# The first part of the taps and sums moved between two frequency steps of a gating stage

## The chip, the cores and the metric

The program runs on one core of a Trainium2 chip, as one launch. The metric is the device time of that launch in microseconds (us). The kernel before took 20391.88 us (median of three runs, 20390.27 to 20393.62).

Five engines work side by side and meet at semaphores: TensorE (PE in the profile; PEld is its weight load), VectorE (DVE), ScalarE (ACT), GpSimd (POOL) and SyncE (SP), which here issues all the DMA copies. Matmul results land in PSUM, everything else lives in SBUF.

## The reference

Two layers act on an image batch of 8 x 1024 channels x 48 x 48. The first (a group norm, a scan per channel chunk, a projection) is not touched by the change. The second is a gate over groups of 32 channels:

```python
x_h = gx.mean(axis=3, keepdims=True); x_w = gx.mean(axis=2, keepdims=True)
hw = jnp.einsum('oc,bcln->boln', w1, cat) + b1[None, :, None, None]
gated = gx * sigmoid(xh_g) * sigmoid(xw_g^T)
x1 = group_norm(gated)                       # per channel, gamma and beta
dw = conv3x3_depthwise(gx, w_dw) + b_dw
x2 = jnp.einsum('oc,bchw->bohw', w_pw, dw) + b_pw
freq_mag = jnp.abs(jnp.fft.rfft2(gx, norm='ortho'))
fmap = _bilinear_resize(freq_mag.mean(axis=-1), h, w)
s1 = softmax(x1.mean(...)); s2 = softmax(x2.mean(...))
wts = jnp.einsum('bc,bchw->bhw', s1, x2) + jnp.einsum('bc,bchw->bhw', s2, x1)
return gx * sigmoid(wts[:, None] + freq_feat)
```

## The kernel before

The gate is the last stage of the launch, `gated_group` (from line 1376). It works on 64 tiles. A tile is 128 channels (four groups of 32) by 2304 pixels. One call of `step` treats four tiles at once, each at another depth of a pipeline: STAT (norm of the input), FREQ (the Fourier transform, the taps), GATE (gating, softmax, the frequency map) and OUT (the selection and the sigmoid). Every engine has its own `step` that lists its work in a fixed order; an engine takes its list from top to bottom and stops at a wait until that is met. Four steps make the body of a loop on each engine, with some steps written out before and after it.

TensorE's list in a step, with the line of each: transposes of the input (L1590, 24 of them), a small bias matmul (L1596), the frequency products along the rows, called y here (L1602, 24 matmuls, each two passes in the trace), a small mean matmul (L1608), the transposes of y (L1615, 24), a small variance matmul (L1621), the taps and the sums (L1631 and L1633, six matmuls each, in three parts called e = 0, 1, 2), a softmax column (L1643), a small product (L1647), the frequency products along the columns, called z here (L1654 and L1656), the frequency map (L1661), the gates (L1666, L1667), a row (L1669) and the selection (L1679, six matmuls, two passes each).

The big results go to `ring`, three PSUM buffers, part e of a group to buffer e. `take` waits until whoever read that buffer's last content is done. The transposes of y wait until all three parts of y have been copied by VectorE (L1794, `y_copied`).

VectorE's list in a step: the row softmax and the gating of the tile (L1763 to L1770), statistics of the next input (L1778), the copies of y (L1794), the spread (L1801 to L1805), statistics of the gated tile (L1810 to L1814), column sums (L1817) and features, the rest of the softmax (L1833 to L1837, `softmax_row`, for which TensorE's L1643 waits), the copies of the three parts of the taps from `ring` into the padded image `up` (L1844), the tail of the norm (L1848 to L1857), the frequency sums (L1862, L1865), the final add (L1873), the map (L1879) and small columns that end at L1895.

`up` has one copy for all tiles. SyncE copies it out with nine DMAs, one per tap, into `v` (L1522), with two waits: the `up` of that tile is whole, and the selection of the step before (L1679) has ended. VectorE may not write the next tile's `up` before those nine copies are complete: that is the wait `shifted(dve, i, f - 1)` ahead of L1844, on the semaphore `taps_shifted`. Ahead of the nine in SyncE's list stand the store of a finished tile (L1530), the load of its residual (L1533) and the load of a new input (L1512), 1152 KB each.

```python
if e == 0:
    shifted(dve, i, f - 1)
```

ScalarE copies the sums from `ring` into `v` (L1939), the transposed y into `yt` (L1921), squares z (L1949) and applies the sigmoids. GpSimd multiplies the gated tile (L1980), the finished tile (L1985), adds the squares (L1977) and normalises the input (L1990).

Of the kernel before, what the change touches and what calls it, by code (L numbers as in the profile page):

```python
# [17 lines left out]
ACT = mybir.ActivationFunctionType  # L18

B, C, H, W = 8, 1024, 48, 48  # L20
# [1345 lines left out]

STAT, FREQ, GATE, OUT, DONE = 3, 2, 1, 0, -1


def gated_group(nc, d):  # L1370

    with ExitStack() as ctx:
# [109 lines left out]
        def two(t):  # L1482
            return t.rearrange("p (a n) -> p a n", a=2)
# [56 lines left out]
        def _(pe):  # L1540
# [13 lines left out]

            before = [()]
            reader = dict(xt="xt_copied", gsum="gsum_copied", y="y_copied", sel="sigmoid_done", yt="yt_copied",
                          u="u_padded", z="z_squared")

            def take(i, e, *users):

                for kind0, k0 in before[0]:
                    wait(pe, reader[kind0], i, k0, e + 1, 3)
                if e == 2:
                    before[0] = users
                return ring[e]

            def shift():
                before[0] = tuple((kind, k - UN) for kind, k in before[0])
                for b in range(2):
                    small_before[b] = (small_before[b][0], small_before[b][1] - UN)  # L1570
# [11 lines left out]

            def step(i, k, on):
                f, g = k + FREQ, k + GATE
                if on(FREQ):
                    wait(pe, "gx_ready", i, f)
                    for e in range(3):
                        dst = take(i, e, ("xt", f))
                        for s in range(8):
                            ins = pe.transpose(dst[0:96, s // 4, s % 4 * P:(s % 4 + 1) * P],  # L1590
                                               gx[f % UN][:, (8 * e + s) * 96:(8 * e + s + 1) * 96], ident[:])
                        ins.then_inc(S["xt_filled"], 1)
                if on(OUT):
                    wait(pe, "gated_bias", i, k)
                    take_small(0, "bias", i, k)
                    pe.matmul(bias_ps, ones4[:], s2c[:], start=True, stop=True).then_inc(S["bias_filled"], 1)  # L1596
                if on(FREQ):
                    for e in range(3):
                        dst = take(i, e, ("y", f))
                        wait(pe, "xt_copied", i, f, e + 1, 3)  # L1600
                        for s in range(8):
                            ins = pe.matmul(dst[:, s // 4, s % 4 * 96:(s % 4 + 1) * 96], xt[:, (8 * e + s) * P:(8 * e + s + 1) * P],  # L1602
                                            dft_w[:], start=True, stop=True)
                        ins.then_inc(S["y_filled"], 1)
                if on(STAT):
                    wait(pe, "tile_stats", i, k + STAT)
                    take_small(0, "mean", i, k + STAT)
                    pe.matmul(mean_ps, group[:], mv[:, 0:1], start=True, stop=True).then_inc(S["mean_averaged"], 1)  # L1608
                if on(FREQ):
                    for e in range(3):  # L1610
                        dst = take(i, e, ("yt", f))
                        wait(pe, "y_copied", i, f, per=3)
                        for s in range(8):
                            q = 8 * e + s
                            ins = pe.transpose(dst[0:96, s // 4, s % 4 * P:(s % 4 + 1) * P],  # L1615
                                               y[:, q, :, :].rearrange("p h r -> p (h r)"), ident[:])
                        ins.then_inc(S["yt_filled"], 1)
                if on(STAT):
                    wait(pe, "spread_ready", i, k + STAT)
                    take_small(1, "var", i, k + STAT)  # L1620
                    pe.matmul(var_ps, group[:], spread[:], start=True, stop=True).then_inc(S["var_averaged"], 1)  # L1621

                users = (("u", f),) * on(FREQ) + (("gsum", k),) * on(OUT)
                if on(OUT):
                    wait(pe, "gated_weights", i, k)
                for e in range(3 if users else 0):
                    dst = take(i, e, *users)
                    for a in range(2):
                        t = e * LC + a * HB
                        if on(FREQ):  # L1630
                            taps_in = pe.matmul(dst[0:TAPS * G, a, 0:HB], lhs_u[:], gx[f % UN][:, t:t + HB], start=True, stop=True)  # L1631
                        if on(OUT):
                            gated_in = pe.matmul(dst[64:64 + G, a, 0:HB], lhs_g[:], gated[k % 2][:, t:t + HB], start=True,  # L1633
                                                 stop=True, tile_position=(0, 64))
                    if on(FREQ):
                        taps_in.then_inc(S["u_filled"], 1)
                    if on(OUT):
                        gated_in.then_inc(S["gsum_filled"], 1)
                if on(GATE):

                    wait(pe, "softmax_row", i, g)
                    take_small(1, "softmax", i, g)
                    pe.matmul(s2_ps, srow_t[:], ident[0:1, 0:1], start=True, stop=True).then_inc(S["softmax_filled"], 1)  # L1643
                if on(FREQ):
# [3 lines left out]
                    for e in range(3):  # L1648
                        dst = take(i, e, ("z", f))
                        wait(pe, "yt_copied", i, f, min(3, e + 2), 3)  # L1650
# [19 lines left out]
                if on(OUT):  # L1670
                    for e in range(3):
                        dst = take(i, e, ("sel", k))
                        if e == 0:
# [13 lines left out]
        def _(dve):  # L1687
# [67 lines left out]
            def image(t):  # L1755
                return t.rearrange("p (h w) -> p h w", w=W)

            def step(i, k, on):
                s_, f, g = k + STAT, k + FREQ, k + GATE
# [37 lines left out]
                if on(STAT):  # L1797
# [7 lines left out]
                    dve.scalar_tensor_tensor(out=spread[:], in0=diff[:], scalar=diff[:], in1=mv[:, 1:2], op0=ALU.mult,  # L1805
                                             op1=ALU.add).then_inc(S["spread_ready"], 1)
                if on(GATE):
                    wait(dve, "gated_ready", i, g)
# [29 lines left out]
                if on(FREQ):  # L1838
                    for e in range(3):
# [3 lines left out]
                        dst = up[:].rearrange("p (h w) -> p h w", w=WP)[:, 1 + 16 * e:17 + 16 * e, 1:1 + W]  # L1843
                        dve.tensor_copy(dst.rearrange("p (a h) w -> p a h w", a=2),  # L1844
                                        ring[e][0:TAPS * G, :, 0:HB].rearrange("p a (h w) -> p a h w", w=W)).then_inc(S["u_padded"], 1)
# [54 lines left out]
        def _(act):  # L1900
# [6 lines left out]
            act.wait_ge(s_setd, SETUP_OPS)  # L1907

            def step(i, k, on):
                s_, f, g = k + STAT, k + FREQ, k + GATE  # L1910
# [4 lines left out]
                if on(GATE):  # L1915
                    wait(act, "row_shifted", i, g)
                    act.activation(srow_t[:], srow_t[:], ACT.Exp).then_inc(S["row_exp"], 1)
                if on(FREQ):
# [14 lines left out]
                if on(OUT):  # L1933
                    for e in range(3):
                        wait(act, "gsum_filled", i, k, e + 1, 3)
                        if e == 0:
                            wait(act, "sel_filled", i, k - 2, per=3)
                        dst = v[k % 2][64:64 + G, :].rearrange("p (h w) -> p h w", w=WP)[:, 16 * e:16 * e + 16, 0:W]
                        act.activation(dst.rearrange("p (a h) w -> p a h w", a=2),  # L1939
                                       ring[e][64:64 + G, :, 0:HB].rearrange("p a (h w) -> p a h w", w=W), ACT.Identity  # L1940
                                       ).then_inc(S["gsum_copied"], 1)
                if on(FREQ):
# [155 lines left out]
```

## Time and profile before

| | us |
|---|---|
| median of three runs | 20391.88 |
| the profiled execution | 20389.5 |
| its span | 20387.3 |
| first transposes of the gate stage (L1590) start at | 18086.5 |

TensorE's clock has two levels, 2.4 GHz (shown as 1.00) and 1.2 GHz (0.50). The share that was granted stands with each stretch as PEclk. In the trace rows below, the first number is the start in us from the span's start, the second the duration; "idle before" is how long the engine sat still before that row and what ended the wait. Rows that follow each other on one line of the code are merged, with their count at the end.

### The profile page before, as it was taken

The numbers are of one execution on the slowest core, as the hardware profiler recorded it, in microseconds if no ns is written. First come the engines' busy times: TensorE is split into PE (matmuls) and PEld (weight loads), VectorE is DVE, ScalarE is ACT, GpSimd is POOL, SyncE is SP. The second block draws the span as 40 slices with busy tenths as digits, with TensorE's granted clock in tenths as the row PEclk, the third lists the DMA queues.
The fourth block names the chain that finished last, engine by engine and source line by source line (L and its number), as shares of the span: only waits on it lengthen the run. The fifth ranks groups of instructions, "written<-read, shape, count | busy, mean of one in ns | idle before, by whom it ended". The sixth has DMA issues, their size and how long they took to land. (4 is left out here: it accounts for less than half of the span.)

```text
span 20387.3 us, 236366 instructions
## 1 busy us (share of the span) xinstructions
PE 15358.2 (75%) x59692; PEld 5858.8 (29%) x59692; DVE 17600.0 (86%) x14540; ACT 11469.0 (56%) x16181; POOL 15970.1 (78%) x5612
## 2 busy tenths in 40 slices
PE   6666777667777767677777777677777799989999
PEld 3211111111111111111111111111111455556666
DVE  5499999999999999999999999999999422258888
ACT  7666666666666666666666666666666211135555
POOL 4499999999999999999999999999999433324444
PEclk8766666666666666666666666666666899999999
DMA  5477777777777777777777777777777333323323
GB/s 208 148 177 175 179 177 175 179 177 174 179 177 175 179 177 175 179 177 175 178 177 178 177 174 179 178 174 179 177 174 178 116 112 111 111 83 117 110 110 112
DMA packets 1458824, 3295.80 MB, mean 162 GB/s; under 512 B 297201, under 2 KB 520196, under 8 KB 1430532
## 3 DMA queue, kind: packets, MB, share of 16 engines
q1 hardware_dynamic: 1457412, 3279.78, 62.3%
q8 instruction: 544, 8.91, 0.2%
q14 instruction: 868, 7.11, 0.1%
HBM read 2555.89 MB, written 700.71 MB: 160 GB/s over the span
## 5 line engine op out<-in xcount | busy, mean ns | idle before, releaser
L662 POOL TENSOR_TENSOR dbu<-du,bb 128x1536 f32<-128x1536 f32 x3072 | 10538.7, 3444 | 1022.9 <-DVE h L766 1002.6
L766 DVE TENSOR_TENSOR_SCAN h<-psum_da,dbu 128x768 f32<-128x768 f32 (+1 forms) x6144 | 10475.0, 1740 | 194.4 <-ACT psum_da L572 167.0
L572 ACT ACTIVATE psum_da<-delta,a_neg 128x768 f32<-128x768 f32 x6144 | 5516.7, 903 | 5006.9 <-DVE h L766 4954.3
L773 DVE TENSOR_TENSOR h<-h,psum_c 128x1536 f32<-128x1536 f32 x2304 | 3974.7, 1725 | 1.0 <-PE psum_c L409 1.0
L426 PE MATMUL psum_y<-h,fold 128*32 128x384 f32 x24576 | 3666.7, 708 | 1.3 <-DVE h L773 1.1
L409 PE MATMUL psum_c<-parts,pick 96*128 96x384 bf16 x2304 | 998.0, 433 | 3266.4 <-DVE h L773 3265.2
L670 POOL TENSOR_TENSOR h<-h,cb 128x1536 f32<-128x1536 f32 x768 | 2439.7, 3177 | 0.0
L1241 PE MATMUL proj_psum<-proj_y,proj_w 128*128 128x384 f32 x6144 | 1991.9, 487 | 17.2 <-ACT proj_y L1317 17.2
L409 PEld LDWEIGHTS psum_c<-parts,pick 96*128 96x128 bf16 x2304 | 233.1, 101 | 5565.6 <-DVE h L773 5471.7
L417 PE MATMUL psum_y<-u,diag_d 128*128 128x384 f32 x1536 | 1112.9, 879 | 531.3 <-DVE z L781 531.3
L1284 DVE SCALAR_TENSOR_TENSOR proj_xin<-proj_psum,proj_bias,proj_xin 128x768 f32<-128x768 f32 x192 | 195.3, 1017 | 1524.9 <-PE proj_psum L1241 1524.9
L1241 PEld LDWEIGHTS proj_psum<-proj_y,proj_w 128*128 128x128 f32 x6144 | 1168.6, 190 | 833.5 <-issue 20.8
L1346 POOL TENSOR_TENSOR proj_y<-proj_y,proj_rstd 128x768 f32<-128x768 f32 x192 | 340.8, 1817 | 1343.4 <-ACT proj_rstd L1314 1343.4
L386 PE MATMUL psum_w<-xs,w_z 64*128 64x512 f32 (+1 forms) x1280 | 1169.1, 1013 | 40.5 <-DVE delta L752 25.5
L393 PE MATMUL psum_w<-u,w_step 128*128 128x384 f32 x1536 | 1072.7, 794 | 0.0
L426 PEld LDWEIGHTS psum_y<-h,fold 128*32 128x32 f32 x24576 | 689.9, 134 | 1189.3 <-issue 1186.6
L1308 ACT ACTIVATE proj_sq<-proj_y 128x768 f32<-128x768 f32 x192 | 158.1, 841 | 1240.4 <-DVE proj_y L1263 871.4
L382 PE MATMUL psum_w<-xs,w_conv_a 128*128 128x512 f32 (+1 forms) x1280 | 746.1, 667 | 115.1 <-ACT ym L579 92.1
L417 PEld LDWEIGHTS psum_y<-u,diag_d 128*128 128x128 f32 x1536 | 446.9, 321 | 1276.0 <-DVE z L781 1045.3
L434 PE MATMUL psum_w<-z,w_out 128*64 128x384 f32 x1536 | 539.2, 797 | 337.1 <-DVE delta L752 336.0
L1989 POOL TENSOR_TENSOR gate_norm_in<-gate_rstd,gate_nb 128x1 f32<-128x1 f32 x64 | 12.1, 190 | 995.8 <-DVE gate_nb L1857 995.8
L639 POOL TENSOR_TENSOR du<-delta,u 128x768 f32<-128x768 f32 x384 | 696.7, 1814 | 69.5 <-DVE delta L752 69.5
(240 smaller groups left out, 19975.4 us busy)
## 6 DMA issues: line engine op xcount, KB each, us to landing
delta<-delta_spill SPq DMA_DIRECT2D x1536, 384.0 KB, 7.0
du<-delta_spill SPq DMA_DIRECT2D x1536, 384.0 KB, 12.5
bb<-bc_spill SPq DMA_DIRECT2D x6144, 96.0 KB, 2.5
delta_spill<-delta SPq DMA_DIRECT2D x384, 384.0 KB, 2.9
delta_spill<-du SPq DMA_DIRECT2D x384, 384.0 KB, 3.2
cb<-bc_spill SPq DMA_DIRECT2D x1536, 96.0 KB, 2.5
xs<-normed_input SPq DMA_DIRECT2D x640, 192.0 KB, 3.3
norm_x<-in_x SPq DMA_DIRECT2D x192, 384.0 KB, 6.2
```

The source lines that it names most:

```text
L382: pe.matmul(w, w_conv_a[:], xs[j][:, 3 + s.start:3 + s.stop], start=True, stop=False)
L386: pe.matmul(psum_w[:, 0:s.stop - s.start], w_z[:], xs[j][0:DM, 3 + s.start:3 + s.stop], start=True, stop=True).then_inc(s_fill, 1)
L393: pe.matmul(w, w_step[:], u[j][:, q * HB:(q + 1) * HB], start=False, stop=True).then_inc(s_fill, 1)
L409: pe.matmul(psum_c[:, 0:HB], pick[:, (g - 1) * P:g * P], parts[:, t:t + HB], start=True, stop=True).then_inc(s_c, 1)
L417: pe.matmul(psum_y[:, a, 0:HB], diag_d[:], u[j][:, t:t + HB], start=True, stop=False)
L426: ins = pe.matmul(psum_y[32 * b:32 * b + 32, a, 0:HB], fold[:], h[:, g * DB + b, a * HB:(a + 1) * HB], start=False, stop=(g == DB - 1), ti ...
L572: act.activation(psum_da[k % DA_RING][:, 1:LC + 1], delta4[k // DS % 2][:, b, :], ACT.Exp, scale=a_neg[:, g * DB + b:g * DB + b + 1]).then ...
L662: pool.tensor_tensor(dbu[k // 2 % DBU_RING][:, :, 1:LC + 1], du4[k // DS % 2][:, b:b + 2, :], spread(bb[g][:], 2, LC), ALU.mult).then_inc( ...
L670: pool.tensor_tensor(h[:, b:b + 2, 0:LC], h[:, b:b + 2, 1:LC + 1], spread(cb[:], 2, LC), ALU.mult).then_inc(s_pmul, 1)
L766: dve.tensor_tensor_scan(hk[:, t:LC + 1], psum_da[k % DA_RING][:, t:LC + 1], dbu[k // 2 % DBU_RING][:, k % 2, t:LC + 1], 0.0, ALU.mult, AL ...
L773: dve.tensor_tensor(h[:, g * DB:(g + 1) * DB, t:t + HB], h[:, g * DB:(g + 1) * DB, t + 1:t + 1 + HB], spread(psum_c[:, 0:HB], DB, HB), ALU ...
L1241: ins = pe.matmul(psum[q % 2][:, a, 0:HB], w[:, k, m * P:(m + 1) * P], y[e % TRIO][k][:, a * HB:(a + 1) * HB], start=(k == 0), stop=(k == ...
```

## The change

TensorE makes part e = 0 of the taps and sums before the transposes of y, not after them; parts 1 and 2 stay where they were. So that part 0 can keep ring buffer 0, the transposes of y now go to the buffers in the order 1, 2, 0, and `take` remembers the readers of each buffer by itself. VectorE's copy of taps part 0 moves from behind the softmax row to right behind the spread, and takes its two waits along. ScalarE copies sums part 0 ahead of the transposed y. Nothing is added or left out: each engine does the same instructions, in another order.

```diff
+YT_AT = (1, 2, 0)
...
-            def take(i, e, *users):
+            def take(i, r, *users):
-                for kind0, k0 in before[0]:
-                    wait(pe, reader[kind0], i, k0, e + 1, 3)
-                if e == 2:
-                    before[0] = users
-                return ring[e]
+                for kind0, k0, n0 in before[r]:
+                    wait(pe, reader[kind0], i, k0, n0, 3)
+                before[r] = users
+                return ring[r]
...
+                taps_and_sums(i, k, on, 0)
                 if on(FREQ):
                     for e in range(3):
-                        dst = take(i, e, ("yt", f))
+                        dst = take(i, YT_AT[e], ("yt", f, e + 1))
                         wait(pe, "y_copied", i, f, per=3)
...
+                for e in (1, 2):
+                    taps_and_sums(i, k, on, e)
...
+            def pad(i, f, e):
+                wait(dve, "u_filled", i, f, e + 1, 3)
+                if e == 0:
+                    shifted(dve, i, f - 1)
+                dst = up[:].rearrange("p (h w) -> p h w", w=WP)[:, 1 + 16 * e:17 + 16 * e, 1:1 + W]
+                dve.tensor_copy(dst.rearrange("p (a h) w -> p a h w", a=2),
+                                ring[e][0:TAPS * G, :, 0:HB].rearrange("p a (h w) -> p a h w", w=W)).then_inc(S["u_padded"], 1)
...
                     dve.scalar_tensor_tensor(out=spread[:], in0=diff[:], scalar=diff[:], in1=mv[:, 1:2], op0=ALU.mult,
                                              op1=ALU.add).then_inc(S["spread_ready"], 1)
+                if on(FREQ):
+                    pad(i, f, 0)
                 if on(GATE):
                     wait(dve, "gated_ready", i, g)
...
                 if on(FREQ):
-                    for e in range(3):
-                        wait(dve, "u_filled", i, f, e + 1, 3)
-                        if e == 0:
-                            shifted(dve, i, f - 1)
...
+                    for e in (1, 2):
+                        pad(i, f, e)
...
+                if on(OUT):
+                    copy_sums(i, k, 0)
                 if on(FREQ):
                     for e in range(3):
                         wait(act, "yt_filled", i, f, e + 1, 3)
-                        act.activation(two(yt[:, e * 1024:(e + 1) * 1024]), ring[e][0:96, :, :], ACT.Identity).then_inc(S["yt_copied"], 1)
+                        act.activation(two(yt[:, e * 1024:(e + 1) * 1024]), ring[YT_AT[e]][0:96, :, :], ACT.Identity).then_inc(S["yt_copied"], 1)
```

TensorE, one step of the loop body, from the mean matmul to the variance matmul, in the kernel before (semaphores that share a number with an older stage are printed under the older name):

```order
L1608 MATMUL gate_small<-gate_mv,gate_group 128x1 [waits norm0_group_rstd,gate_tile_stats]
L1615 MATMUL gate_ring<-gate_ident,gate_y 96x128 [waits gate_y_copied]
L1615 MATMUL gate_ring<-gate_ident,gate_y 96x128 x7
L1615 MATMUL gate_ring<-gate_ident,gate_y 96x128 [waits gate_y_copied]
L1615 MATMUL gate_ring<-gate_ident,gate_y 96x128 x7
L1615 MATMUL gate_ring<-gate_ident,gate_y 96x128 [waits gate_y_copied]
L1615 MATMUL gate_ring<-gate_ident,gate_y 96x128 x7
L1621 MATMUL gate_small<-gate_spread,gate_group 128x1 [waits gate_row_shifted,gate_spread_ready]
```

The same place of TensorE's list in the changed kernel (L1595 and L1597 are the taps and the sums, L1637 the transposes of y):

```order
L1629 MATMUL gate_small<-gate_mv,gate_group 128x1 [waits norm0_group_rstd,gate_tile_stats]
L1595 MATMUL gate_ring<-gate_gx,gate_lhs_u 36x384 [waits gate_y_copied,norm0_centred]
L1597 MATMUL gate_ring<-gate_gated,gate_lhs_g 4x384
L1595 MATMUL gate_ring<-gate_gx,gate_lhs_u 36x384
L1597 MATMUL gate_ring<-gate_gated,gate_lhs_g 4x384
L1637 MATMUL gate_ring<-gate_ident,gate_y 96x128 [waits gate_y_copied]
...
L1455 REGISTER_ALU [waits gate_u_padded]
L1637 MATMUL gate_ring<-gate_ident,gate_y 96x128 [waits gate_y_copied,gate_gsum_copied]
L1637 MATMUL gate_ring<-gate_ident,gate_y 96x128 x7
L1643 MATMUL gate_small<-gate_spread,gate_group 128x1 [waits gate_row_shifted,gate_spread_ready]
```

Four matmuls now stand ahead of the transposes, and the last third of the transposes waits for `u_padded`, VectorE's copy of taps part 0.

VectorE, the same step in the kernel before, from the spread to the copies into `up` (`out_filled` is the printed name of `taps_shifted`, the nine DMA copies of the tile before):

```order
L1805 SCALAR_TENSOR_TENSOR gate_spread<-gate_diff,gate_mv 128x1 [waits gate_var_averaged,gate_mean_read]
L1810 BN_STATS gate_gstats<-gate_gated 128x6 [waits gate_gated_ready]
...
L1817 TENSOR_REDUCE gate_cols<-gate_gx 128x48
...
L1837 TENSOR_TENSOR gate_srow_t<-gate_srow_t,gate_srec 1x128 [waits gate_row_inverse]
L1463 REGISTER_ALU [waits gate_u_filled]
L1844 COPY gate_up<-gate_ring 36x16x48 [waits out_filled]
L1844 COPY gate_up<-gate_ring 36x16x48 [waits gate_u_filled] x2
```

And in the changed kernel (L1822 is the spread, L1772 the copies into `up`, L1856 the end of the softmax row):

```order
L1822 SCALAR_TENSOR_TENSOR gate_spread<-gate_diff,gate_mv 128x1 [waits gate_var_averaged,gate_mean_read]
L1464 REGISTER_ALU [waits gate_u_filled]
L1772 COPY gate_up<-gate_ring 36x16x48 [waits out_filled]
L1829 BN_STATS gate_gstats<-gate_gated 128x6 [waits gate_gated_ready]
...
L1836 TENSOR_REDUCE gate_cols<-gate_gx 128x48
...
L1856 TENSOR_TENSOR gate_srow_t<-gate_srow_t,gate_srec 1x128 [waits gate_row_inverse]
L1772 COPY gate_up<-gate_ring 36x16x48 [waits gate_u_filled] x2
```

One copy, with the wait for the nine DMA copies, moved ahead of the statistics, the column sums and the softmax row; two copies stayed.

## Rows read from the trace of the kernel before

**Rows 1.** The page's slices: granted TensorE clock in 40 equal parts of the span.
```profile
PEclk8766666666666666666666666666666899999999
```
**Rows 2.** Three consecutive steps: start:end, length, busy time of each engine, PEclk, DMA.
```profile
19387.66:19420.88 33.22, 31.92 (x198) 21.80 (x199) 31.24 (x57) 19.32 (x24) 15.48 (x6) 1.00 0.32 118
19420.88:19455.44 34.56, 33.48 (x199) 23.19 (x198) 31.07 (x56) 19.41 (x24) 14.57 (x6) 0.95 0.32 116
19455.44:19496.62 41.18, 37.68 (x201) 27.11 (x200) 30.34 (x58) 19.64 (x24) 15.85 (x6) 0.83 0.27 98
```
**Rows 3.** TensorE in the first of these steps.
```profile
19387.52 5.58 PE L1602 MATMUL gate_ring<-gate_dft_w,gate_xt 96*128 96x96 f32 x48
...
19394.30 2.80 PE L1615 MATMUL gate_ring<-gate_ident,gate_y 128*96 128x128 f32 x24 [1.06 <-DVE gate_y L1794]
...
19406.17 0.38 PE L1643 MATMUL gate_small<-gate_ident,gate_srow_t 1*128 1x1 f32 x2
...
19407.13 5.27 PE L1656 MATMUL gate_ring<-gate_dft_h,gate_yt 96*128 96x96 f32 x46
...
19413.87 4.27 PE L1679 MATMUL gate_ring<-gate_v,gate_sel 68*128 68x400 f32 x12
```
**Rows 4.** VectorE in the same step.
```profile
19394.32 2.34 DVE L1805 SCALAR_TENSOR_TENSOR gate_spread<-gate_diff,gate_mv 128x1 f32<-128x1 f32 x1
...
19404.90 0.28 DVE L1837 TENSOR_TENSOR gate_srow_t<-gate_srow_t,gate_srec 1x128 f32<-1x128 f32 x1
19405.11 2.67 DVE L1844 COPY gate_up<-gate_ring 36x768 f32<-36x768 f32 x3
```
**Rows 5.** GpSimd in the same step.
```profile
19391.56 5.08 POOL L1985 TENSOR_TENSOR gate_out<-gate_out,gate_gx 128x2304 f32<-128x2304 f32 x1
```
**Rows 6.** SyncE's issues of the nine copies of `up`, this step and the next.
```profile
19385.03 7.05 SPq L1522 DMA_DIRECT2D gate_v<-gate_up  x9
...
19418.26 6.01 SPq L1522 DMA_DIRECT2D gate_v<-gate_up  x9
```
**Rows 7.** Stretches of 1 us: VectorE busy, PEclk, DMA share, GB/s.
```profile
19396.00:19397.00 1.00, 1.00 (x2) 1.00 0.16 67
19397.00:19398.00 1.00, 1.00 (x4) 1.00 0.02 10
...
19430.00:19431.00 1.00, 1.00 (x3) 0.50 0.14 58
19431.00:19432.00 1.00, 1.00 (x3) 0.91 0.00 0
```
**Rows 8.** The page's DMA issues: the map's store, KB, median us to landing.
```profile
frequency_map<-gate_fmap SPq DMA_DIRECT2D x64, 36.0 KB, 1.6
```
**Rows 9.** Stretches of TensorE: busy time, PEclk, DMA share, GB/s.
```profile
19427.50:19431.50 4.00, 3.97 (x22) 0.57 0.16 65
19394.20:19397.20 3.00, 2.90 (x27) 1.00 0.20 80
...
19459.80:19463.00 3.20, 3.13 (x15) 0.50 0.53 188
...
19468.30:19470.30 2.00, 1.88 (x9) 0.50 0.00 0
```
**Rows 10.** TensorE at a turn of the loop.
```profile
19459.87 7.34 PE L1602 MATMUL gate_ring<-gate_dft_w,gate_xt 96*128 96x96 f32 x33 [2.54 <-issue]
...
19468.42 4.60 PE L1615 MATMUL gate_ring<-gate_ident,gate_y 128*96 128x128 f32 x24 [0.94 <-DVE gate_y L1794]
```
**Rows 11.** The chain that ended last, near its end: start, us, what.
```profile
20349.17 8.31 PE gate_ring L1679 x12
```
**Rows 12.** All runs of L1656: durations in ns, min/median/max.
```profile
L1656 PE MATMUL gate_ring<-gate_dft_h,gate_yt x2944: 246/275/275, 18104.9 to 20327.4; 96*128 96x96 f32 x197
```
**Rows 13.** L1602: TensorE's and its weight load's idle time until an issue (us, times).
```profile
  issue: 60.8, 26
```
**Rows 14.** A long stretch of the stage, columns as in the first windows.
```profile
18423.98:20100.77 1676.79, 1597.63 (x9261) 1110.56 (x9261) 1456.46 (x2633) 914.21 (x1083) 718.18 (x236) 0.94 0.30 112
```

More of the change, by code:

```diff
@@ L1581, in take_small @@
                 small_before[bank] = (kind, k)
[L1583 to L1586, printed above, removed]
-                    for e in range(3):
[L1588 to L1610, printed above, removed]
-                        dst = take(i, e, ("yt", f))
[L1612 to L1624, printed above, removed]
@@ L1625, in step, with taps_and_sums @@
+            def taps_and_sums(i, k, on, e):
+                f = k + FREQ
+                users = (("u", f, e + 1),) * on(FREQ) + (("gsum", k, e + 1),) * on(OUT)
+                if on(OUT) and e == 0:
                     wait(pe, "gated_weights", i, k)
-                for e in range(3 if users else 0):
+                if users:
                     dst = take(i, e, *users)
@@ L1638, in step @@
                         gated_in.then_inc(S["gsum_filled"], 1)
+            def step(i, k, on):
+                f, g = k + FREQ, k + GATE
+                if on(FREQ):
+                    wait(pe, "gx_ready", i, f)
+                    for e in range(3):
+                        dst = take(i, e, ("xt", f, e + 1))
+                        for s in range(8):
+                            ins = pe.transpose(dst[0:96, s // 4, s % 4 * P:(s % 4 + 1) * P],
+                                               gx[f % UN][:, (8 * e + s) * 96:(8 * e + s + 1) * 96], ident[:])
+                        ins.then_inc(S["xt_filled"], 1)
+                if on(OUT):
+                    wait(pe, "gated_bias", i, k)
+                    take_small(0, "bias", i, k)
+                    pe.matmul(bias_ps, ones4[:], s2c[:], start=True, stop=True).then_inc(S["bias_filled"], 1)
+                if on(FREQ):
+                    for e in range(3):
+                        dst = take(i, e, ("y", f, e + 1))
+                        wait(pe, "xt_copied", i, f, e + 1, 3)
+                        for s in range(8):
+                            ins = pe.matmul(dst[:, s // 4, s % 4 * 96:(s % 4 + 1) * 96], xt[:, (8 * e + s) * P:(8 * e + s + 1) * P],
+                                            dft_w[:], start=True, stop=True)
+                        ins.then_inc(S["y_filled"], 1)
+                if on(STAT):
+                    wait(pe, "tile_stats", i, k + STAT)
+                    take_small(0, "mean", i, k + STAT)
+                    pe.matmul(mean_ps, group[:], mv[:, 0:1], start=True, stop=True).then_inc(S["mean_averaged"], 1)
+                taps_and_sums(i, k, on, 0)
+                if on(FREQ):
+                    for e in range(3):
+                        dst = take(i, YT_AT[e], ("yt", f, e + 1))
+                        wait(pe, "y_copied", i, f, per=3)
+                        for s in range(8):
+                            q = 8 * e + s
+                            ins = pe.transpose(dst[0:96, s // 4, s % 4 * P:(s % 4 + 1) * P],
+                                               y[:, q, :, :].rearrange("p h r -> p (h r)"), ident[:])
+                        ins.then_inc(S["yt_filled"], 1)
+                if on(STAT):
+                    wait(pe, "spread_ready", i, k + STAT)
+                    take_small(1, "var", i, k + STAT)
+                    pe.matmul(var_ps, group[:], spread[:], start=True, stop=True).then_inc(S["var_averaged"], 1)
+                for e in (1, 2):
+                    taps_and_sums(i, k, on, e)
@@ L1648, in step @@
                     for e in range(3):
-                        dst = take(i, e, ("z", f))
+                        dst = take(i, e, ("z", f, e + 1))
                         wait(pe, "yt_copied", i, f, min(3, e + 2), 3)
@@ L1671, in step @@
                     for e in range(3):
-                        dst = take(i, e, ("sel", k))
+                        dst = take(i, e, ("sel", k, e + 1))
                         if e == 0:
@@ L1933, in step @@
                 if on(OUT):
[L1934 to L1941, printed above, removed]
+                    for e in (1, 2):
+                        copy_sums(i, k, e)
                 if on(FREQ):
```

19 lines of the change are left out of this document (13 added, 6 removed).

## The prediction

> **What bounds the kernel now.** The page's slices place the change: the gate stage is the last tenth of the span, where the clock digits stand at 9 [rows 1]; nothing before it moves. There I read the windows of three consecutive steps, one tile each: 33.22, 34.56 and 41.18 us, TensorE busy nearly throughout [rows 2]. They differ in the clock: 1.00, 0.95, 0.83. The timeline of TensorE in the first step shows what the change aims at: before the transposes of y (L1615) it sits idle for 1.06 us, waiting for VectorE's last copy of y [rows 3]. In some steps this idle costs more than itself: the transposes then run at 0.57 of the clock, and the step is 34.56 us instead of 33.22 [rows 2, 9]. So the gap is worth 1.06 us in a plain step, and 1.3 us more where the clock falls.
>
> VectorE's row for the same step says that it is a second bound: busy for 31.24 of 33.22 us [rows 2]. After the last copy of y it is stopped in the spread (L1805), 2.34 us for a one-column operation, up to 19396.66; GpSimd's L1985 ends at 19396.64 [rows 4, 5]. From there VectorE works without a break to the end of the softmax row (L1837) at 19405.18, 8.52 us [rows 4], and TensorE's L1643 needs that row. It starts at 19406.17 [rows 3], so VectorE is ahead there by 0.99 us. That is all the slack there is: less than the gap that the change takes away.
>
> A plain step: the long stretch holds 47 steps (9261 matmul passes, some 197 recorded in each) in 1676.8 us [rows 14, 2], 12 of them, one in four, with a turn of the loop. With 41 us for those, the other 35 take 33.85 on average; I use 33.9. The 26 waits for an issue count TensorE and its weight load separately: 13 turns [rows 13]. So of 64 steps 51 are plain.
>
> **The change, part by part.** TensorE: four matmuls of part 0 move into the gap, in the same number and shape. The 1.06 us before L1615 go. By itself TensorE would then reach the softmax column (L1643) 1.06 us earlier.
>
> VectorE: one of three copies of the taps, 0.9 us (2.67 for three, L1844 in [rows 4]), now stands before the statistics, the column sums and the softmax row. Without any wait the row is ready 0.9 us later, at 19406.1, and TensorE, earlier by 1.06, stands idle before L1643. The gap has moved; a plain step of 33.2 us stays one.
>
> But the copy brings its wait along, and what it waits for is late. SyncE issues the nine copies of `up` from 19385.03 on, behind 1152 KB loads [rows 6]; DMA packets flow until about 19397.1, 12.1 us after the first issue, and in the next step until about 19430.9, 12.7 us after 19418.26 [rows 6, 7]. No DMA is issued behind them there, so the end of the traffic is their end. In the kernel before, the wait stood at 19405.11 [rows 4], 8 us later, and cost nothing. Now it stands at 19396.66. The trace does not show when the completion is counted. From below: at the last packets, 12.1 us after the first issue. From above: the map's store, small and alone, takes 1.6 us from issue to landing [rows 8], so 12.7 + 1.6 = 14.3. I take 13.4, midway between the mean of the two packet ends, 12.4, and 14.3: in the step shown VectorE waits from 19396.66 to 19398.43, 1.8 us. The Trainium skill bears on this (DMA: Bandwidth & Descriptors, section Anatomy of one DMA): a fixed 2 us or so per DMA is mostly spent after the last byte, until the semaphore is written. By the Trainium skill's figure completion would be near 14.4 us and a step 36.1 us, an estimate close to my upper bound; no row here shows the tail of these copies by itself.
>
> Behind the waiting copy VectorE holds the statistics, sums and softmax row; TensorE waits for them at L1643 and, new, for the copy at the last third of the transposes. The step is then a ring through three engines, from first issue to first issue: completion 13.4, start 0.1, copy 0.9, VectorE to the softmax row 8.52 [rows 4], start 0.1, TensorE from L1643 at 19406.17 over z to the end of the selection and the next first issue at 19418.26, 12.09 [rows 3, 6]. Sum 35.1 us; with the bounds 33.8 and 36.0. No slack is left in it. Against 33.9: +1.2 us (-0.1 to +2.1), over 51 steps +61 us (-5 to +107).
>
> Steps with a turn of the loop: after the stall in L1602 TensorE is late and the wait is long met, so the 0.94 us before L1615 [rows 10] are won, less some 0.3 for taps at half clock: -0.6 x 13 = -8 us.
>
> ScalarE's part-0 copy and the order 1, 2, 0 cost nothing: ScalarE is busy 19 of 33 us [rows 2], and each buffer's new reader is done before TensorE returns to it, except the copy of taps just priced. If the wait were gone, this reader would be hidden behind two thirds of the transposes (1.9 of 2.80 us [rows 3]).
>
> **The clock.** TensorE's idle time, 1.06 us before, grows to the step's surplus, about 3 us, in two places: before the last third of the transposes, and before L1643. The second: after the copy TensorE needs one third of the transposes (0.9), the variance matmul and two thirds of the taps (two thirds of the 9.07 us from 19397.10 to 19406.17, so 6.1 [rows 3]), together 7.1 us, VectorE 8.5 + 0.1. That leaves 1.4 us idle, followed by 0.5 us of matmuls one column wide. Before, 1.06 us of idle was enough for a fall in about half the plain steps; so falls will come here too, ahead of z. z has the shape of L1602, and at a turn L1602 shows how that shape fares: 33 passes in 7.34 us at 0.50 against 48 in 5.58, with the clock at 0.50 from 19459.8 on into the transposes at 19470 [rows 3, 9, 10]. In the kernel before no z runs at half clock, its slowest pass takes what the median takes [rows 12]. So the price has no row of its own. From below 1.3 us, the fall on the transposes. From above z doubled, +5 us, plus the selection at 8.31 instead of 4.27 [rows 3, 11], together 9. I take 7, nearer to the turn's row since the shapes agree. Of these 2.2 come back in the next step, since the nine copies are then issued late while the loads ahead of them are not, and TensorE arrives late enough not to idle: 4.8 us net. After a fall there is no gap in the next step, so at most every second step has one; I take 20 of 51: +96 us (0 to 26 x 6 = +156).
>
> **Sum**, against the profiled execution's own 20389.5 us (2.2 around the span): +61 - 8 + 96 = +149, or 20538.5; the median of the runs is 2.4 above that execution, so 20541. I say 20540.
>
> **Rivals.** (1) The wait comes, the costly falls do not: 20391.9 + 61 - 8 = 20445 us. For it: in the first step shown the clock stays at 1.00 after the gap of 1.06 us [rows 3, 9]. The Trainium skill is on this side (TensorE: Matmul & The Clock Gate, section HAM oscillation): it ties the fall to idle gaps longer than any here. The trace disagrees with that already: 0.57 after 1.06 us.
>
> (2) Faster: the nine copies are complete when the spread ends. The place is VectorE's copy of part 0, the price of the wait 0. The plain step is then 33.2 us, and without falls the result is -0.7 x 51 - 8 = -44 us: 20348. It decides at a wait of 0.6 us, where the new step equals the old mean; the packets alone, to 19397.1, make 0.4 us in one step, and 1.2 in the other. Against it: completion cannot come before the packets.
>
> (3) Heavier: completion near 14.3 us and a fall in every second step: 51 x 2.1 - 8 + 26 x 6 = +255, 20645 us.
>
> **How the numbers follow.** Forecast 50%, rival 1 25%, rival 2 10%, rival 3 15%. The likeliest is the forecast, 20540. The range leaves out most of rival 2 and half of rival 3: 20420 to 20630; the forecast's own is 20470 to 20610. A measurement tells 0.2%, 41 us, from no change: faster (under 20351) needs rival 2 without any fall, 0.07; within it a part of rival 2 and the low end of rival 1, 0.15; slower 0.78.
>
> **What would show it.** In the changed kernel's trace VectorE's first copy into `up` (L1772) has idle time before it, about 1.8 us in plain steps, ended by a DMA; the last third of the transposes (L1637) and L1651 of TensorE have idle time, the latter 1.4 us, ended by VectorE's softmax row; no idle before the first transposes of y; PEclk 0.50 in z and the selection of about a third of the steps; plain steps without a fall at 35.1 us. Wrong, if L1772 follows the spread at once, if plain steps are 33.2 us, or if z stays at 1.00 throughout.

## The result, and the profile after

| | before | changed |
|---|---|---|
| median, us | 20391.08 (20389.86 to 20393.62) | 20549.92 (20518.07 to 20553.62) |
| profiled execution, us | 20389.5 | 20553.62 |

Ratio 1.0075, 95% interval 1.0062 to 1.0088: slower by 159 us, where 149 were forecast. In the changed kernel y is L1623, the transposes of y L1637, the softmax column L1651, z L1662 and L1664, the selection L1687, the spread L1822, the copies into `up` L1772, the softmax row L1856 and the nine DMA copies L1523.

The page's slices of the changed kernel; the gate stage is again at the right end.

```profile
PEclk8766666666666666666666666666666999988888
```

Before, eight of these digits were 9 [rows 1]; now the last five are 8. Three consecutive steps, in the columns of [rows 2]:

```profile
19902.44:19937.28 34.84, 32.19 (x200) 21.75 (x199) 31.16 (x57) 19.42 (x24) 15.45 (x6) 1.00 0.31 114
19937.28:19981.29 44.01, 41.72 (x201) 28.75 (x199) 32.97 (x62) 19.60 (x24) 21.16 (x7) 0.77 0.37 143
19981.29:20013.70 32.41, 32.05 (x200) 21.72 (x199) 27.19 (x51) 19.31 (x24) 9.10 (x5) 1.00 0.18 54
```

A step with the new wait, one in which the clock falls as well, and one behind such a fall, in which TensorE has no idle time of over 0.4 us. VectorE and SyncE's copies in the first of them:

```profile
19909.24 2.17 DVE L1822 SCALAR_TENSOR_TENSOR gate_spread<-gate_diff,gate_mv 128x1 f32<-128x1 f32 x1
19913.03 0.95 DVE L1772 COPY gate_up<-gate_ring 36x768 f32<-36x768 f32 x1 [1.63 <-DMA gate_v<-gate_up]
...
19922.21 0.28 DVE L1856 TENSOR_TENSOR gate_srow_t<-gate_srow_t,gate_srec 1x128 f32<-1x128 f32 x1
```
```profile
19899.96 6.73 SPq L1523 DMA_DIRECT2D gate_v<-gate_up  x9
```

The copy of part 0 stands behind the spread and waits 1.63 us for the nine copies; it goes on 13.07 us after their first issue (19913.03 - 19899.96). In the whole run it waits for them 34 times (us in all, times):

```profile
  DMA gate_v<-gate_up: 79.3, 34
```

In these steps it goes on 11.2 to 15.3 us after the first issue, with a median of 13.4. TensorE in the first two steps:

```profile
19911.10 1.95 PE L1637 MATMUL gate_ring<-gate_ident,gate_y 128*96 128x128 f32 x16
19914.22 1.05 PE L1637 MATMUL gate_ring<-gate_ident,gate_y 128*96 128x128 f32 x8 [1.18 <-DVE gate_up L1772]
19922.55 0.38 PE L1651 MATMUL gate_small<-gate_ident,gate_srow_t 1*128 1x1 f32 x2 [1.14 <-DVE gate_srow_t L1856]
19923.51 5.27 PE L1664 MATMUL gate_ring<-gate_dft_h,gate_yt 96*128 96x96 f32 x46
19930.41 4.27 PE L1687 MATMUL gate_ring<-gate_v,gate_sel 68*128 68x400 f32 x12
...
19948.89 1.08 PE L1637 MATMUL gate_ring<-gate_ident,gate_y 128*96 128x128 f32 x8 [0.99 <-DVE gate_up L1772]
19957.40 0.38 PE L1651 MATMUL gate_small<-gate_ident,gate_srow_t 1*128 1x1 f32 x2 [1.30 <-DVE gate_srow_t L1856]
19958.37 8.75 PE L1664 MATMUL gate_ring<-gate_dft_h,gate_yt 96*128 96x96 f32 x46
19968.94 8.21 PE L1687 MATMUL gate_ring<-gate_v,gate_sel 68*128 68x400 f32 x12
```

The idle time of 1.06 us ahead of the transposes [rows 3] is gone. Two others are there instead: about 1.1 us before the last third of the transposes and 1.1 to 1.3 us before the softmax column. The second step is like the first up to there, but z takes 8.75 us and the selection 8.21. A window over that stretch shows the clock at its lower level, 1.2 GHz, for 20.5 us:

```profile
19959.70:19980.20 20.50, 20.50 (x71) 15.51 (x70) 14.05 (x21) 7.86 (x9) 10.97 (x5) 0.50 0.43 162
```

Sixty steps of each trace sorted by kind (length from y's first matmul to that of the next step, mean in us; the first three steps of the stage are left out):

| kind of step | before | changed |
|---|---|---|
| no stall of the loop, no long fall | 47 at 33.95 | 16 at 35.58 |
| of these: no fall at all | 24 at 33.23 | 10 at 35.02 |
| of these: a short fall at the transposes or taps | 23 at 34.71 | 6 at 36.51 |
| z and selection at half clock | none | 18 at 44.93 |
| the step behind such a fall | none | 18 at 32.36 |
| turn of the loop with a stall in y | 13 at 40.53 | 8 at 39.51 |
| sum of the sixty | 2122.6 | 2276.5 |

From it, the difference of 154 us: plain steps 60 x 1.63 = +98; falls 18 x (44.93 + 32.36 - 2 x 35.58) = 18 x 6.1 = +110; stalls at turns 8 x 3.9 - 13 x 6.6 = -54. Some 10 us more lie outside the sixty steps, 7 of them in the first three, which makes the 164 us between the two profiled executions.

The six changed steps with a short fall are longer for another reason than the fall: VectorE's wait for the nine copies is 2.5 to 3.7 us in them. At the same idle time ahead of L1637, 1.85 and 1.88 us, a step takes 35.61 us with a short fall and 35.55 without, and one with 3.14 us and no fall takes 36.92.

### The profile page after: what moved, and what is told of

The parts are those of the page before. It is cut to its first block and busy times, and to the rows that moved or that the text cites. A ratio compares the mean times of both kernels' runs of the same rounds, so it can differ in the third digit from the quotient of the medians.

```text
span 20551.5 us, 236366 instructions
## 1 busy us (share of the span) xinstructions
PE 15432.4 (75%) x59692; PEld 5917.2 (29%) x59692; DVE 17562.7 (85%) x14540; ACT 11469.3 (56%) x16181; POOL 15974.2 (78%) x5612
## 5 line engine op out<-in xcount | busy, mean ns | idle before, releaser
L2009 POOL TENSOR_TENSOR gate_norm_in<-gate_rstd,gate_nb 128x1 f32<-128x1 f32 x64 | 12.1, 190 | 1108.5 <-DVE gate_nb L1871 1108.5
```

## Experiments

Each is compared with runs of the kernel before on the same chip; differences are medians against that. The theory: the slowdown is a wait for DMA copies plus falls of the clock that the gap ahead of z brings. The rival: the DMA wait is the whole cause.

**Two buffers for `up`.**

```
-        up = sb("up", [TAPS * G, (H + 2) * WP])
+        up = [sb(f"up{j}", [TAPS * G, (H + 2) * WP]) for j in range(2)]
...
-                    shifted(dve, i, f - 1)
+                    shifted(dve, i, f - 2)
```

> The changed kernel with two buffers for the padded taps, so that VectorE's copies of step k wait for the nine DMA copies of step k-2, done long before; order of the work unchanged. Theory (the slowdown is two things: the DMA wait in front of VectorE's first copy, and falls of the clock that the idle time ahead of the softmax column brings): the idle time before the first copy into up goes, the idle time of TensorE before the softmax column stays at about 1.0 us (8.5 us of VectorE against 7.1 to 7.5 of TensorE behind the same copy), plain steps take 33.2 us, and z still runs at half clock in a third of the steps; 20391 - 36 - 8 + 12 to 20 falls x 8 us = 20440 to 20510 us. Rival (the DMA wait is the whole cause, the falls come from it too): no z at half clock, 20345 us.

20427.99 us, ratio 1.0018 (1.0008 to 1.0028), +40. Of the 159 us, 119 are gone: a little more than the theory said (its range began at 20440), and far less than the rival. All idle time before the copies into `up` that ends with a DMA is gone; z still falls:

```profile
19708.86:19741.92 33.06, 31.96 (x200) 21.81 (x199) 31.01 (x57) 19.33 (x24) 15.41 (x6) 1.00 0.33 121
19741.92:19784.28 42.36, 41.52 (x201) 28.80 (x199) 33.15 (x62) 19.51 (x24) 20.86 (x7) 0.76 0.39 149
```
```profile
19760.38 0.38 PE L1651 MATMUL gate_small<-gate_ident,gate_srow_t 1*128 1x1 f32 x2 [0.84 <-DVE gate_srow_t L1857]
19761.34 8.64 PE L1664 MATMUL gate_ring<-gate_dft_h,gate_yt 96*128 96x96 f32 x46
```

The plain step is 33.06 us, as expected. With no wait at all, 0.84 us of idle time ahead of the softmax column is followed by z at half clock. The rival is out. The gap alone does not decide, though: 35 of the sixty steps have it, with 0.7 to 1.1 us, and z falls behind 15 of them; the plain step shown has 0.78 us and no fall. What decides between them no run here shows.

**Control: two buffers in the kernel before**, with the same edit.

> Control: the kernel before with two buffers for the padded taps. Theory: the DMA wait cost nothing there (it stands 8 us later), so the time is 20391 us within 0.1%. Rival (the second buffer by itself makes something faster or slower, by the place of the copies in memory): a change of over 20 us, which the other kernels with two buffers would then have as well.

20385.30 us, ratio 0.9999 (0.9989 to 1.0009). The wait cost nothing there, and the second buffer does nothing by itself, to some 20 us.

**The wait alone, in the kernel before.**

```
+                if on(FREQ):
+                    shifted(dve, i, f - 1)
                 if on(GATE):
                     wait(dve, "gated_ready", i, g)
...
-                        if e == 0:
-                            shifted(dve, i, f - 1)
```

> The kernel before with one edit: VectorE waits for the nine DMA copies of the last step right behind the spread, ahead of the statistics, where the changed kernel's copy of part 0 stands; no instruction is moved. Theory (the wait's early place is one half of the slowdown, and the idle time that it hands to TensorE ahead of the softmax column makes the clock fall over z): ring of 13.4 + 0.1 + 8.52 + 0.1 + 12.09 = 34.2 us in plain steps, idle time of about 1 us before the softmax column, z at half clock in 10 to 20 steps: 20391 + 51 x 0.3 + 10 to 20 x 6 = 20465 to 20525 us. Rival (it is the copy's 0.9 us in front of the softmax row that hurts, the wait is hidden): 20391 us, no idle before the softmax column.

20495.53 us, ratio 1.0051 (1.0035 to 1.0066), +107. With no instruction moved, the early wait makes two thirds of the slowdown, by falls over z again: 14 of the sixty steps have one. The profiled execution is the longest of the four, 20543.76 us against 20478 to 20499, so the others may have fewer. A step with a fall and the one behind it, and what VectorE's next instruction waits for (the whole run; us, times):

```profile
19816.79:19862.61 45.82, 41.69 (x201) 28.91 (x199) 33.43 (x62) 19.36 (x24) 20.18 (x7) 0.78 0.35 134
19862.61:19895.65 33.04, 31.95 (x200) 21.80 (x199) 27.80 (x51) 19.32 (x24) 10.39 (x5) 1.00 0.18 56
```
```profile
L1812 DVE BATCH_NORM_STATS2 gate_gstats<-gate_gated x384: 536/543/564, 18125.7 to 20497.9; 128x6 f32<-128x384 f32 x192
  DMA gate_v<-gate_up: 80.9, 39
```

**The nine copies issued first.** SyncE issues them ahead of the new input's load.

```
-                if on(STAT + 1):
-                    ...
-                    sp.dma_start(x[t % 2][:], tile_of(d["x1"], i, t)).then_inc(s_x[t % 2], 16)
                         sp.dma_start(v[t % 2][r, 0:n], up[r, off:off + n]).then_inc(s_shift, 16)
+                if on(STAT + 1):
+                    ...
+                    sp.dma_start(x[t % 2][:], tile_of(d["x1"], i, t)).then_inc(s_x[t % 2], 16)
```

> The changed kernel with SyncE issuing the nine copies of the taps ahead of the next tile's 1152 KB load instead of behind it; one buffer, one wait as in the changed kernel. Theory (the completion is late because the copies share the DMA engines with the loads in front of them): the copies are complete about 10 to 11 us after the first issue instead of 13.4, VectorE's wait ahead of the first copy into up falls to under 0.3 us, and what is left is the case of two buffers: plain steps of 33.1 us, idle time of 0.8 to 0.9 us before the softmax column, z at half clock in about one step in four, 20400 to 20450 us. Rival (the nine copies take their 12 to 13 us by themselves, whatever stands in front): the wait stays at 1.3 us or more and the time at 20550 us.

20442.83 us, ratio 1.0029 (1.0017 to 1.0041), +54. SyncE and VectorE in one step:

```profile
19405.04 7.54 SPq L1518 DMA_DIRECT2D gate_v<-gate_up  x9
19412.86 0.34 SPq L1523 DMA_DIRECT2D gate_x<-first_layer  x1
```
```profile
19414.35 2.18 DVE L1824 SCALAR_TENSOR_TENSOR gate_spread<-gate_diff,gate_mv 128x1 f32<-128x1 f32 x1
19416.46 0.94 DVE L1774 COPY gate_up<-gate_ring 36x768 f32<-36x768 f32 x1
```

The copy into `up` follows the spread at once, 11.42 us after the first issue, so the nine copies were complete by then. In the whole run 3 waits for them are left, 5.1 us together, against 34 with 79.3 us. The new input's 1152 KB load in front of them made the wait; with the copies first the time is that of two buffers, within the intervals.

**The softmax column behind the first third of z**, in the changed kernel and in that with two buffers.

```
-                if on(GATE):
-                    wait(pe, "softmax_row", i, g)
-                    ...
                         ins.then_inc(S["z_filled"], 1)
+                        if e == 0:
+                            row_and_mean()
```

> The changed kernel with the softmax column and the one-column product behind it moved after the first third of z on TensorE; the DMA wait on VectorE stays. Theory: no idle time of TensorE directly ahead of z, so z stays at 1.00. The ring of the DMA wait then closes through TensorE's copy-to-taps path (7.1 us) instead of VectorE's 8.5, so a plain step is 35.1 - 1.4 = 33.7 us, with some cheap falls on the transposes: 20370 to 20440 us. Rival (the gap ahead of the last third of the transposes, which stays, makes the falls): z still at half clock in about 20 steps, about 20550 us.

> The changed kernel with both edits: two buffers for the padded taps, softmax column after the first third of z. Theory: neither gap is left, the steps take what the gap-free steps of the changed kernel take now, about 32.4 us: 20391 - 51 x 1.5 - 8 = 20307 us (20295 to 20350), and z at 1.00 throughout. Rival (the earlier copy of the taps is too much for VectorE in any case, which is busy 31.2 us of each step, and takes the next idle time elsewhere): steps of 33.2 us or more, 20350 us to 20400 us.

20591.59 us, ratio 1.0098 (1.0081 to 1.0115), and 20591.74 us, with the same ratio and interval: +204 both. No theory and no rival said this; the rival for two buffers had the idle time go elsewhere, but at 20400 us at the most. TensorE, two buffers, shows why:

```profile
19713.47 0.38 PE L1651 MATMUL gate_small<-gate_ident,gate_srow_t 1*128 1x1 f32 x2
...
19720.19 0.27 PE L1683 MATMUL gate_small<-gate_ident,gate_m 128*1 128x128 f32 x1 [1.57 <-DVE gate_fmap L1900]
19720.48 8.12 PE L1693 MATMUL gate_ring<-gate_v,gate_sel 68*128 68x400 f32 x12
```

The gap ahead of z is gone and stands one wait further on, ahead of the last transposes (L1683), which write the buffer that VectorE's copy of the map reads. The column now starts 2.3 us after VectorE's softmax row is ready, where it had been 0.1, and VectorE, which needs it, is late there. Every step then has its selection at half clock (the three steps from 19693.64 take 38.77, 39.99 and 38.77 us). The second buffer makes no difference: in steps this long the nine copies are complete in time in nearly all of them.

**Both gaps covered.** Two buffers; the softmax column after four matmuls of z, the last transposes after a third of the selection.

```
+                            if p == 4:
+                                row_and_mean()
...
                         ins.then_inc(S["sel_filled"], 1)
+                        if e == 0 and on(FREQ):
+                            take_small(1, "row", i, f)
+                            pe.transpose(row_ps, m2[:], ident[:]).then_inc(S["row_filled"], 1)
```

> The changed kernel with two buffers for the padded taps, the softmax column and the one-column product behind it moved after the first four matmuls of z (1.1 us of TensorE's work for the 0.9 us gap), and the transposes of the softmax input (the last small ones) moved behind the first third of the selection (1.4 us of work for the wait on VectorE's copy of the map, which was 1.6 us when the softmax column stood behind a whole third of z). Theory: no idle time of over 0.3 us on TensorE in a plain step, 32.2 to 32.4 us for each, no falls in z or the selection; 20391 - 51 x 1.6 - 8 = 20300 us (20270 to 20340). Rival (VectorE, busy 31.2 us of each step, cannot follow; the idle time appears at a third place): falls remain and the time is 20350 us or more.

20331.99 us, ratio 0.9971 (0.9960 to 0.9981), -57: faster than the kernel before. Four consecutive steps, the last with a turn of the loop:

```profile
19605.45:19637.85 32.40, 32.07 (x200) 21.60 (x199) 31.13 (x56) 19.43 (x24) 16.18 (x5) 1.00 0.31 117
19637.85:19670.99 33.14, 32.12 (x200) 21.60 (x199) 32.51 (x57) 19.44 (x24) 16.45 (x5) 1.00 0.32 122
19670.99:19705.24 34.25, 32.33 (x201) 21.52 (x199) 33.28 (x59) 19.47 (x24) 16.68 (x6) 1.00 0.36 127
19705.24:19745.12 39.88, 38.13 (x200) 25.35 (x199) 29.35 (x57) 19.32 (x24) 15.61 (x6) 0.83 0.25 96
```

The clock falls at the turns, and in the rest of the stage's last sixty steps once. In part the rival is right too: VectorE, busy 32.5 of 33.1 us in the second step, now sets the plain step, and the gain is 57 us instead of 90. The only idle time of TensorE over 0.3 us in that step ends with VectorE's copy into `up`:

```profile
19649.34 1.08 PE L1637 MATMUL gate_ring<-gate_ident,gate_y 128*96 128x128 f32 x8 [0.88 <-DVE gate_up L1783]
```

**The same two moves with one buffer**, so with the wait.

> The changed kernel with the two moves on TensorE (softmax column after four matmuls of z, the last transposes after a third of the selection) and one buffer, so with the DMA wait. Theory (the wait has a price of its own only through the ring; the costly falls come from the idle time ahead of z and the selection, not from the one ahead of the last third of the transposes): plain steps of 33.4 to 34.0 us with about 1.2 us of idle time before the last third of the transposes, short falls there at 1.3 us each in up to half of the steps, none in z: 20370 to 20430 us. Rival (the wait's idle time makes costly falls wherever it stands): 20500 us or more.

20448.15 us, ratio 1.0031 (1.0019 to 1.0043), +59. A step, and TensorE in it:

```profile
19605.04:19641.53 36.49, 32.33 (x201) 21.52 (x199) 33.44 (x59) 19.47 (x24) 16.76 (x6) 1.00 0.34 119
```
```profile
19618.65 1.08 PE L1637 MATMUL gate_ring<-gate_ident,gate_y 128*96 128x128 f32 x8 [2.99 <-DVE gate_up L1782]
...
19627.73 4.68 PE L1668 MATMUL gate_ring<-gate_dft_h,gate_yt 96*128 96x96 f32 x40
```

The theory's range, up to 20430 us, is missed by 18 us: the wait leaves 1.6 to 4.1 us of idle time before the last third of the transposes in nearly every plain step, not 1.2. In the step shown it is 2.99 us, more than any gap shown ahead of z, and there is no fall. Two other steps with 2.99 us there do have one. Where one comes outside the turns in this kernel, but once at the transposes or taps, it lasts 3.4 us (6.8 in three steps) and costs 1.2 us at the same idle time: 35.78 against 34.54 us, both with 2.28 us. So it is the place of a gap and not its length that set the price here.

**Control: the two moves in the kernel before.**

> Control: the kernel before with the two moves on TensorE alone (softmax column and the one-column product after four matmuls of z, the last transposes behind a third of the selection). Theory (before the change there is no idle time at either place, and the only gap, ahead of the transposes of y, is untouched): 20391 us within 0.15%. Rival (the two moves by themselves are what made the kernel with two buffers fast): 20350 us or less.

20392.06 us, ratio 1.0003 (0.9993 to 1.0013). They do nothing clear of the noise where nothing waits.

**Only the first of the moves**, with two buffers.

> The changed kernel with two buffers and only the first of the two moves: the softmax column after four matmuls of z; the last transposes stay in front of the selection. Theory (the 0.9 us go on to the next wait): about 1.2 us of idle time ahead of the last transposes (0.3 us there now, and TensorE 0.9 us earlier), followed by falls of the clock over the selection and the next input transposes, as when the column stood behind a third of z: 20450 us or more. Rival (four matmuls of z are little enough to leave VectorE in time for its copy of the map): 20330 us.

20372.81 us, ratio 0.9997 (0.9988 to 1.0007), -15, no difference clear of the noise. The gap came back as the theory said, the time did not: it missed by some 77 us.

```profile
19577.42 0.27 PE L1683 MATMUL gate_small<-gate_ident,gate_m 128*1 128x128 f32 x1 [1.06 <-DVE gate_fmap L1900]
19577.72 6.52 PE L1693 MATMUL gate_ring<-gate_v,gate_sel 68*128 68x400 f32 x12
```

Falls come in every second step, but nearly all are 6.8 or 10.2 us long and not 20.5, and all but one of the stalls at the turns of the loop are gone (below). Why these falls are short no run shows.

**Copies first, and the two moves**, one buffer.

> The changed kernel with SyncE's nine copies issued ahead of the 1152 KB load and the two moves on TensorE; one buffer for the padded taps. Theory (a second buffer is not needed when the copies are complete 10.6 to 11.5 us after the first issue): as with two buffers and the two moves, 20332 us within 0.1%. Rival (with TensorE's part of the ring shorter by the filled gaps, the next wait for the copies comes due 0.9 us sooner and bites again): 20380 us or more.

20336.31 us, ratio 0.9974 (0.9965 to 0.9984), -52. No second buffer is needed.

Four of these make a square, in us against the kernel before:

| | gaps ahead of z and the last transposes | covered |
|---|---|---|
| one buffer, with the wait | +159 (the change) | +59 |
| two buffers | +40 | -57 |

The wait is worth 119 and 116 us, the gaps 99 and 97. What is left without either is the change itself: -57, since the two moves alone make +4. Each figure of the square is known to some 20 to 27 us, so the close agreement of the pairs is partly chance; that the wait and the gaps each cost around 100 us is not.

## Why the prediction was right, and where it was not

The mechanism, all three parts of it (the wait, the gap, the falls), came as forecast, and each of its marks is in the rows. VectorE's first copy into `up` waits 1.63 us for a DMA in the step shown (1.8 forecast); the gap before the softmax column is 1.1 to 1.3 us (1.4); plain steps without a fall take 35.02 us (35.1); z and the selection run at half clock in 18 of sixty steps (20 of 51 forecast).

The completion of the nine copies was put at 13.4 us between the bounds 12.1 and 14.3. In the step shown it is 13.07, and 13.4 is the median of the 34 waits; the bounds were too narrow, with 11.2 to 15.3 measured. The Trainium skill (DMA: Bandwidth & Descriptors, section Anatomy of one DMA, which describes the path through GpSimd) would have most of 2 us behind the last byte. The DMA share by 1 us of that step shows less:

```profile
19911.00:19912.00 1.00, 1.00 (x9) 0.91 (x9) 0.41 (x1) 0.72 (x1) 0.39 (x1) 1.00 0.19 77
19912.00:19913.00 1.00, 1.00 (x10) 0.79 (x8) 0.00 (x0) 0.88 (x2) 0.00 (x0) 1.00 0.02 10
```

The last packet of data starts at about 19912.1 (10 GB/s against 77 the us before) and VectorE goes on at 19913.03: 0.9 us. By the packet's own record it takes 0.36 us, which leaves 0.6 us behind the end of the traffic. By the skill's figure the plain step would have been 36.1 us, by the estimate in the prediction; it is 35.02.

Three terms were of another size, and they partly cancel: plain steps +98 us instead of +61 (the table reckons all sixty steps, the forecast 51), turns -54 instead of -8, falls +110 instead of +96. That the sum came within 15 us of the 164 is in part luck.

The fall was priced at 7 us gross and 4.8 net. It measures 44.93 - 35.58 = 9.4 gross and 6.1 net: z and the selection each lose about 3.5 to 4 us and the next input transposes 1.6. The upper bound of the text, 9 us, was nearer than the 7 that it took, and even that is passed: it had no term for the input transposes.

The mean of the sixteen plain steps is 35.58 us, not 35.1. The six that lift it are those with a wait of 2.5 to 3.7 us, in which the copies are complete 13.9 to 15.2 us after the first issue. They also have short falls, which the text left out of the new plain step, but these cost next to nothing here (35.61 against 35.55 us above).

The turns of the loop were to give back 0.6 us each, -8 in all. They gave back 54: five of the thirteen stalls did not occur, which makes 33, and the other eight cost 3.9 us above a plain step instead of 6.6, which makes 21. The missing stalls were not foreseen; had the turns given back 8 us as forecast, the change would have cost some 210 us, 60 more than the forecast.

Three slips in the working change little: 19430.9 - 19418.26 is 12.6 us and not 12.7, 8.5 + 0.1 - 7.1 is 1.5 us and not 1.4, and rival 3's time is reckoned from the profiled execution where rival 1's is reckoned from the median.

Rival 1 (the wait without costly falls, 20445 us) is near what the kernel with the wait and the two moves does, 20448, but that is luck: there the plain steps add 93 us and the turns give back 42, where the rival had 61 and 8. In the changed kernel its condition did not hold. The Trainium skill's rule on its side (TensorE: Matmul & The Clock Gate, section HAM oscillation), which ties falls to longer idle gaps, does not hold here: with two buffers 0.84 us ahead of the column was followed by half clock over z, and with the two moves 2.99 us before the transposes was followed by none in the step shown. Rival 2 needed complete copies at the end of the spread. With the copies issued first they nearly always are, and the time was still 20443, since the gap ahead of z stays. So rival 2's 20348 was too low even under its own condition: it counted no falls.

## What to carry to other kernels

An instruction that is moved forward takes its wait along: compare the time at which the awaited DMA is complete with the new place, not with the old one. A gap that is filled on one engine at the cost of another with less slack appears again at the next wait between them, and what follows it there sets its price: find that place, and put work in front of each of the waits, as little as covers the gap, before the version is judged. A total that comes out right can hide terms that do not; sorting the steps by kind shows it.

## What the runs showed of the hardware that was not expected

At a turn of the loop y stalls until an issue in 13 of 13 turns before [rows 10, 13], and in 8 of 13 in the changed kernel. The other five are the turns behind a step with z and selection at half clock: such a turn takes 32.4 us instead of 39.5. In the kernels with the wait alone, two buffers or copies first it is the same at each turn behind such a step (33.0 us with the wait alone). In those with falls of the selection in every step, or in every second one, the stall is seen at no turn and at one turn (y's rows until an issue, with only the first move; in the other two kernels y has no such row):

```profile
  issue: 4.7, 2
```

So a selection at half clock ahead of a turn goes with no stall behind it. What y otherwise waits for there, no run shows: that TensorE's instructions of the next turn are brought in meanwhile is only argued. The missing stalls bring the kernel with falls in every second step level with the kernel before: by the same reckoning as under the table its plain steps add 65 us, and its turns give back 79.
